# Cross-attention steps of a transformer block: another order of key projections, row maxima, drains and lower parts

### Which function is being tuned?

```python
def _L0_xattn_ref(x, context, Wq1, ...):        # x (16,256,128), context (16,1601,96), 16 heads of 64
    h = _ln(x, g1, be1)
    x = _attn(h, h, Wq1, Wk1, Wv1, Wo1, bo1) + x            # self-attention, 256 keys
    h = _ln(x, g2, be2)
    x = _attn(h, context, Wq2, Wk2, Wv2, Wo2, bo2) + x      # cross-attention, 1601 keys
    h = _ln(x, g3, be3)
    y = h @ Wp + bp
    a, gate = (y[..., :FF_HID], y[..., FF_HID:])
    return a * gelu(gate) @ W2 + b2 + x

def _attn(x, ctx, Wq, Wk, Wv, Wo, bo):
    q, k, v = (x @ Wq), (ctx @ Wk), (ctx @ Wv)              # split into heads
    attn = softmax(einsum('bihd,bjhd->bhij', q, k) * scale)
    return einsum('bhij,bjhd->bihd', attn, v) @ Wo + bo
```

### Which lines change?

In a cross step:

- the first half of the keys of step s + 2 is projected between V3 and S6 rather than after V4, and so are its ring entry, its `key_high` and its `key_low`;
- psO is copied to `osb` by VectorE, right before VectorE adds psM;
- the eight maxima stand behind V5, K1, V0, S3, V1, V2, S5, V3 rather than S0, S1, K1, S2, S3, V1, V2, S5;
- the low part of group 4 goes from VectorE to GpSimd and that of group 5 from GpSimd to VectorE;
- the two transposes inside cross steps 2 and 12 take an entry of the ring rather than psS.

In the self-attention steps, the weight products come in another order and one step sooner at the end, the keys of cross step 0 are projected one step sooner, an early maximum goes from behind the last step into step 13, q parts change order, and the loads of `raw_a` and of the context stand ahead of `raw_b`. The first half of the keys of cross step 1 is projected inside cross step 0.

```diff
-        maxima_at = {"S0": 0, "S1": 1, "K1": 2, "S2": 3, "S3": 4, "V1": 5, "V2": 6, "S5": 7}
+        maxima_at = {"V5": 0, "K1": 1, "V0": 2, "S3": 3, "V1": 4, "V2": 5, "S5": 6, "V3": 7}
-        POOLED, OWN = (0, 1, 3, 5), (2, 4, 6)
+        POOLED, OWN = (0, 1, 3, 4), (2, 5, 6)
...
-        KEYS = (NP + 3, NP + 4, NP + 5)
+        KEYS = (NP + 2, NP + 3, NP + 4)
-        products = [(i // (H // WG), i % (H // WG)) for i in range(2 * H // WG)]
-        later_products = dict(zip([s for s in range(2, NP + 3) if s != TURNED], products))
-        places = [(NS - 2, "end"),
+        products = [(n, r) for n in (1, 0) for r in range(H // WG)]
+        later_products = dict(zip(range(2, NP + 2), products))
+        places = [(NS - 3, "end"), (NS - 2, "end"),
                   (NS - 1, "scores"), (NS - 1, "products"), (NS - 1, "values"), (NS - 1, "end"),
-                  (NS, "products"), (NS, "values"), (NS, "last")]
+                  (NS, "products"), (NS, "values")]
...
 TensorE, cross_step
                 score_tiles(f, s, 0)
-                maxima("S0")
-                if s >= 1:
-                    values(f, s - 1, f.G - 2)
+                if s == 0:
+                    project_k(f, 1, 0)
+                else:
+                    values(f, s - 1, 5)
+                maxima("V5")
                 score_tiles(f, s, 1)
-                maxima("S1")
-                if s >= 1:
-                    values(f, s - 1, f.G - 1)
+                if s:
+                    values(f, s - 1, 6)
                 if more:
                     project_k(f, s + 1, 1)
-                if s in (2, PREPF + 2):
-                    pe.wait_ge(f.s_used, f.C * (s + 1) + maxima_at["K1"])
...
                 maxima("K1")
-                for g in range(2, f.G):
+                for g in range(2, 6):
                     score_tiles(f, s, g)
                     maxima("S%d" % g)
-                    if g == (f.G - 1 if more else 3):
+                    if not more and g == 3:
                         side_products(f, s)
                     values(f, s, g - 2)
                     maxima("V%d" % (g - 2))
+                    if g == 3 and s in turned_at:
+                        ring_free(ring_of["turned", s])
+                        (prepare if s == 2 else ff_transpose)(*((f, 1) if s == 2 else (0,)), turn_bank(s))
                 if s + 2 < NS:
                     project_k(f, s + 2, 0)
+                score_tiles(f, s, 6)
+                if more:
+                    side_products(f, s)
+                values(f, s, 4)
...
 ScalarE, cross_step
                 exps(f, s, 0)
+                if s == 0:
+                    key_high(f, 1, 0)
                 exps(f, s, 1)
-                if s >= 1:
-                    o_out(f, s - 1)
                 if more:
                     key_high(f, s + 1, 1)
...
+                exps(f, s, 4)
+                exps(f, s, 5)
+                if s + 2 < NS:
+                    key_high(f, s + 2, 0)
+                exps(f, s, 6)
                 if more and s >= 1:
                     cross_divided(f, s - 1)
                 if s + 2 < NS:
                     q_high(f, s + 2, slot(f, s + 2))
-                    key_high(f, s + 2, 0)
...
 VectorE, join_values
+                dve.wait_ge(f.av_done, f.G * (s + 1))
+                ...
+                nc.vector.tensor_copy(osb[0:w, :], psO[0:w, :]).then_inc(f.o_sb, 1)
                 dve.wait_ge(f.o_sb, s + 1)
                 nc.vector.tensor_tensor(osb[0:w, :], psM[0:w, :], osb[0:w, :], ALU.add).then_inc(f.o_sum, 1)
...
 VectorE, cross_step
-                maxima(0, 1, 2)
+                if s == 0:
+                    key_low(f, 1, 0)
+                maxima(0)
                 if s >= 1:
                     join_values(f, s - 1)
+                maxima(1)
...
                 if more:
                     key_low(f, s + 1, 1)
-                maxima(3, 4)
+                maxima(2, 3)
                 cross_low(f, s, 2)
...
-                maxima(5, 6, 7)
+                maxima(6, 7)
                 if more:
                     join_max(f, s + 1)
-                cross_low(f, s, 4)
-                if more:
                     max_rows(f, s + 1)
-                cross_low(f, s, 6)
+                if s + 2 < NS:
+                    key_low(f, s + 2, 0)
                 if more and s >= 1:
                     denominators(f, s - 1)
+                cross_low(f, s, 5)
+                cross_low(f, s, 6)
                 if s + 2 < NS:
                     q_low(f, s + 2, slot(f, s + 2))
-                    key_low(f, s + 2, 0)
...
 GpSimd, cross_step
-                if s >= 1:
-                    cross_low(f, s - 1, 5)
...
                 cross_low(f, s, 3)
+                if s == PREPC:
+                    split_keys(f, 1, 2)
+                cross_low(f, s, 4)
```

More of the change, by code:

```diff
@@ L246, in xattn_block @@
         assert len(f2.groups[-1]) == 1 and SC == 4 and SW == JW
-        maxima_at = {"S0": 0, "S1": 1, "K1": 2, "S2": 3, "S3": 4, "V1": 5, "V2": 6, "S5": 7}
+        ff = FeedForward(sem)
+        maxima_at = {"V5": 0, "K1": 1, "V0": 2, "S3": 3, "V1": 4, "V2": 5, "S5": 6, "V3": 7}
         assert sorted(maxima_at.values()) == list(range(f2.C)) and f2.G == 7
-        POOLED, OWN = (0, 1, 3, 5), (2, 4, 6)
+        POOLED, OWN = (0, 1, 3, 4), (2, 5, 6)
         THIRD = (HALF + 2) // 3
@@ L262, in all_keys @@
             return key_count(s, len(FIRST) - 1 if s == 0 else 1)
+        PREPF = NP + 2
+        turned_at = {2: (f2.hT_rdy, 2), PREPF + 2: (ff.h_rdy, 1)}
         ring, ring_of = [], {}
@@ L275, in ring_keys @@
                 ring.append((f2.k_lo, key_count(step, j)))
-        ring_keys(1, 0)
         for step in range(NS):
             ring_scores(step, 0)
+            if step == 0:
+                ring_keys(1, 0)
             ring_scores(step, 1)
             ring_keys(step + 1, 1)
-            for g in range(2, f2.G):
-                ring_scores(step, g)
+            ring_scores(step, 2)
+            ring_scores(step, 3)
+            if step in turned_at:
+                ring_of["turned", step] = len(ring)
+                ring.append(turned_at[step])
+            ring_scores(step, 4)
+            ring_scores(step, 5)
             ring_keys(step + 2, 0)
+            ring_scores(step, 6)
         def low_done(gg):
@@ L291, in low_done @@
             return f2.pl_rdy, len(OWN) * step + OWN.index(g) + 1
-        ff = FeedForward(sem)
         f1.mx_rdy = f1.s_used
@@ L303, in xattn_block @@
         FIRSTQ = PREP2 + 2
-        PREPF = NP + 2
-        KEYS = (NP + 3, NP + 4, NP + 5)
+        KEYS = (NP + 2, NP + 3, NP + 4)
         SECONDQ = NS - 2
@@ L355, in group_of, with turn_bank @@
             return t[0:rows, :] if len(f2.groups[g]) > 1 else tile_of(t, slice(0, rows), 0)
+        def turn_bank(step):
+            return f2.stbuf[ring_of["turned", step] % 2][:, 0:NQ]
         tbank = psS[:, 0:NQ]
@@ L419, in _ @@
             load_x(1)
+            load_raw(raw_a[0], CT, wvT2, ld_raw[1])
+            load_raw(raw_a[1], D, wo2, ld_raw[1])
+            load_ctx(0)
             load_raw(raw_b[0], D, wqT2, ld_raw[0])
@@ L424, in _ @@
                                  wkT2[:, hh * H // 2:(hh + 1) * H // 2, c]).then_inc(ld_raw[0], 16)
-            load_ctx(0)
-            load_raw(raw_a[0], CT, wvT2, ld_raw[1])
-            load_raw(raw_a[1], D, wo2, ld_raw[1])
             sp.wait_ge(f2.kprep, 2)
@@ L772, in self_step @@
                     pe.wait_ge(f.vl_rdy, s + 2)
+                    if s == TURNED:
+                        pe.wait_ge(f.hT_rdy, 2)
                     weight_products(*later_products[s])
@@ L922, in _ @@
             self_values(f1, NS - 1, 1, 1)
-            early_maxima(NS, "last")
             pe.wait_ge(cst_pool, 4)
@@ L928, in _ @@
             project_o(f1, NS - 1, 1, 1)
-            project_k(f2, 1, 0)
             turn_max(f2, 0)
@@ L966, in weight_products @@
             def weight_products(n, r):
-                act.wait_ge(wprod_ps, H // WG * n + r + 1)
+                act.wait_ge(wprod_ps, products.index((n, r)) + 1)
                 heads = slice(WG // 2 * r, WG // 2 * (r + 1))
@@ L1051, in o_out @@
             def o_out(f, s):
+                act.wait_ge(f.av_done, s + 4)
+                act.wait_ge(f.op_ps, 2 * (s + f.L) + 1)
                 w = f.DV + 1
[L1054 to L1062, removed]
                 nc.scalar.activation(osb[0:w, :], psO[0:w, :], ACT.Copy).then_inc(f.o_sb, 1)
@@ L1083, in self_step @@
                     v_high(f, s + 1)
+                if s == FIRSTQ:
+                    q_high(f2, 0, slot(f2, 0))
                 if s + 2 < NS:
                     q_high(f, s + 2, slot(f, s + 2))
-                if s == FIRSTQ:
-                    q_high(f2, 0, slot(f2, 0))
                 if s == SECONDQ:
@@ L1108, in cross_step @@
                 exps(f, s, 0)
+                if s == 0:
+                    key_high(f, 1, 0)
                 exps(f, s, 1)
```

(63 more changed lines are left out.)

### What does the profiler show before the change?

How to read it: one execution, slowest core, us unless ns; L and a number is a source line. 1 busy time by engine, 2 the same in 40 slices (tenths; PEclk the granted TensorE clock), 3 DMA queues, 4 the chain that set the end, 5 groups by cost and what they waited for, 6 DMA issues and landing times.

```text
span 521.4 us, 11943 instructions; the slowest of 8 cores (515.6 to 521.4 us)
## 1 busy us (share of the span) xinstructions
PE 472.8 (91%) x4738; PEld 404.5 (78%) x4738; DVE 348.9 (67%) x488; ACT 339.3 (65%) x499; POOL 322.8 (62%) x352
## 2 busy tenths in 40 slices
PE   7897999888979988999999899999989988999897
PEld 6797998766857767888888788887867866888776
DVE  3795777664777666767677666767777657667335
ACT  2685787551757665766767576676757665767763
POOL 4434998461747554767669876868657553754541
PEclk9998999995899989999999999999999989999999
DMA  7964004200000000000000000000000000000000
GB/s 158 143 121 86 1 1 109 64 3 0 3 0 1 1 1 2 2 1 2 1 1 3 1 2 1 2 2 1 1 1 1 2 1 1 2 1 1 2 2 20
DMA packets 15794, 9.79 MB, mean 19 GB/s; under 512 B 11260, under 2 KB 14460, under 8 KB 15740
## 3 DMA queue, kind: packets, MB, share of 16 engines
q1 hardware_dynamic: 15308, 8.90, 8.4%
q10 hardware_dynamic: 432, 0.14, 0.2%
HBM read 8.77 MB, written 0.26 MB: 17 GB/s over the span
## 4 chain that ended last, share of the span: by engine, by line
PE 54%; DVE 15%; issue 12%; ACT 9%; POOL 8%; DMA 1%; POOLq 0%; SPq 0%; DVEq 0%; ACTq 0%
PE psO L668 16%; DVE mx L1213 6%; PE psS L549 5%; PE psB L605 5%; PE psA L605 5%; PE psM L668 3%; PE psB L693 3%; DVE XL L1259 3%; ACT XH L1049 2%; POOL XL L1688 2%; PE psA L580 2%; ACT K2H L993 2%; ACT osum L1034 2%; PE psA L520 2%; DVE osb L1265 1%
## 5 line engine op out<-in xcount | busy, mean ns | idle before, releaser
L1688 POOL TENSOR_TENSOR XL<-XF,XH 124x1024 fp32r<-124x1024 f32 x64 | 164.8, 2576 | 93.7 <-ACT XH L1049 91.8
L1213 DVE TENSOR_REDUCE mx<-psS 128x2 f32<-128x804 f32 x128 | 127.1, 993 | 78.7 <-PE psS L549 78.7
L1259 DVE TENSOR_TENSOR XL<-XF,XH 124x1024 fp32r<-124x1024 f32 (+1 forms) x48 | 76.1, 1586 | 12.3 <-ACT XH L1049 12.3
L1048 ACT ACTIVATE XF<-psB 124x1024 f32<-124x1024 f32 (+1 forms) x56 | 54.4, 971 | 45.7 <-PE psB L605 45.0
L1048 ACT ACTIVATE XF<-psA 124x1024 f32<-124x1024 f32 (+1 forms) x56 | 54.3, 970 | 38.1 <-PE psA L605 37.5
L549 PE MATMUL psS<-K2H,qH 64*128 64x402 f32 x256 | 53.9, 398 | 21.6 <-DVE mx L1213 9.5
L668 PE MATMUL psO<-XH,cvH 64*97 64x512 f32 x208 | 68.8, 404 | 4.7 <-DVE osb L1265 4.7
L668 PE MATMUL psM<-XH,cvH 60*97 60x512 f32 (+1 forms) x208 | 69.5, 408 | 0.0
L668 PE MATMUL psO<-XL,cvH 64*97 64x512 f32 x208 | 67.0, 396 | 2.0 <-POOL XL L1688 2.0
L668 PE MATMUL psM<-XL,cvH 60*97 60x512 f32 (+1 forms) x208 | 67.1, 396 | 0.0
L668 PE MATMUL psO<-XH,cvL 64*96 64x512 f32 x208 | 66.8, 395 | 0.0
(11 more groups left out here) (245 smaller groups left out, 1274.7 us busy)
## 6 DMA issues: line engine op xcount, KB each, us to landing
c_in<-in_ctxN SPq DMA_DIRECT2D x2, 558.0 KB
wvo<-in_wo SPq DMA_DIRECT2D x1, 512.0 KB, 13.1
raw_b<-in_wqT SPq DMA_DIRECT2D x2, 256.0 KB, 10.3
raw_b<-in_wkT SPq DMA_DIRECT2D x4, 128.0 KB, 7.0
raw_b<-in_wkT SPq DMA_DIRECT2D x8, 64.0 KB, 4.4
raw_a<-in_wo SPq DMA_DIRECT2D x2, 256.0 KB, 5.4
wqk<-in_wp SPq DMA_DIRECT2D x1, 512.0 KB, 4.4
cA_in<-in_ctxT SPq DMA_DIRECT2D x2, 200.5 KB
```

Of the source, the lines that this page charges most:

```text
L1048: nc.scalar.activation(group_of(XF[b], g), src, ACT.Exp).then_inc(f.exp_done, 1)
L1213: nc.vector.tensor_reduce(mx[:, :, :].rearrange("p (h t) c -> p h t c", h=2)[:, :, c % NT, c // NT], halves(psS)[:, :, 0:SW], AX.X, ALU.ma ...
L1259: nc.vector.tensor_tensor(lo, full, f32(hi), ALU.subtract).then_inc(f.pl_rdy, 1)
L1688: nc.gpsimd.tensor_tensor(lo, full, f32(hi), ALU.subtract).then_inc(f.pp_rdy, 1)
```

### How long did it take before?

| | |
|---|---|
| time, median of 3 runs | 523.26 us (522.45 to 524.91) |
| profiled execution | 523.42 us, span 521.4 us on the slowest core |
| spans of the cores | 515.6 to 521.4 us, granted clock 0.971 to 0.987 |
| PE busy | 472.8 us, 91% |
| DVE busy | 348.9 us, 67% |
| ACT busy | 339.3 us, 65% |
| POOL busy | 322.8 us, 62% |

### Did it help?

Run time went down by 4.4%.

The changed kernel takes 500.19 us, median of 4 runs (499.33 to 500.67), against 522.86 us of the kernel before: a ratio of 0.9559, 95% interval 0.9527 to 0.9591, or 22.7 us less. The forecast was 514 us with a range of 508 to 521 us, so the direction held and the size did not.

What follows compares the result with a forecast made beforehand. The prediction took TensorE to bound the cross steps, busy 166.13 of 180 us. Its terms summed as 523.3 - 7.5 - 5.5 + 4.5 - 2 = 512.8 us, taken as 514 us, with 508 to 521 us in 8 of 10 cases.

Steps and rivals of the forecast that it cites:

- the term of 2 us: Transposing in a ring buffer and the moved early maximum should give back 2 us together.
- A premise: TensorE's cross steps: the change can only win idle time, 13.9 of 180 us, and at the change from self- to cross-attention.
- The first maximum: Cross steps: TensorE's wait for the high part of the keys should vanish, about 0.55 us in 14 steps, 7.5 us.
- The joined values: V0 in cross steps: with copy and addition on VectorE behind V6, its wait goes, 0.38 us in 15 steps, 5.5 us.
- Maxima close together: Maxima behind V0 and S3, one score group apart: TensorE should wait about 0.3 us in each step, 4.5 us lost.
- Another wait: Cross steps: the 0.40 us that S2 waits for the exponentials of S1 stays.
- The transposes: Transposing in a ring buffer, priced with the moved early maximum: 2 us won together.
- The self-attention part: Only its moved early maximum was priced, within the 2 us shared with transposing in a ring buffer.

### Why the prediction had the direction right and the size wrong

The forecast was 514 us, from a sum of 512.8 us: 7.5 us won at the first maximum of each cross step, 5.5 us at the joined values, 4.5 us lost to maxima standing close together, 2 us won by the transposes and a moved early maximum. The kernel takes 500.2 us. The main cause of the 22.7 us is that TensorE, which bounds the kernel, waits less, and behind fewer long waits it also runs less often at half clock: on the slowest core 22.6 us of span went, and 11.1 us of them are busy time of the same 4738 matmuls. The gain lies in three places of similar weight: about 8 us of step time in the two cross steps that hold a transpose, 7 us in eleven other cross steps, 5 us at a load in the self-attention steps.

The step that failed is the term of 2 us for the two transposes and the moved early maximum, with nothing for the rest of the self-attention part. Tried alone in the kernel before, the transposes gave 7.2 us and the self-attention part 5.3 us, 12.5 us where 2 were taken; that is most of the 12.6 us between the sum and the result. A premise failed with it: that the change can win only what lies in TensorE's idle time. The other terms came out near in their sum, a forecast gain of 8.5 us against 7.3 us measured in eleven ordinary cross steps, but that is partly luck, since their errors cancel, as shown below.

**The first maximum (7.5 us forecast): the mechanism held, about 5.5 us.** At the start of a cross step TensorE makes the scores from which VectorE takes the first of eight maxima for the next step. The forecast said that the wait of 0.55 us there, for the high part of the keys, needs the keys earlier and the maximum later. Keys earlier alone won nothing (1.0031 of the time before): the same matmul then waited 6.8 us in 13 steps for the low part of the queries, instead of 6.6 us in 12 for the keys. Keys earlier with this one maximum later, behind the value products V5, took 0.9895 of the time before, 0.46 us less in an ordinary step; the waits for a reduction grew, from 5.5 to 7.4 us, and took a part back. The forecast read only the wait that ended last. A second one stood behind it, 0.51 us long where the first was 0.55 us, and the forecast priced the two moves as one without seeing that the keys alone are worth nothing. The later maximum alone, with the keys late, was not tried in the kernel before. The other parts need both moves too: with all eight maxima in their new places but the keys at the end of the step again, the changed kernel took 517.2 us, 17.0 us more, for TensorE then waits 0.8 us in 14 steps for the reduction that joins the maxima; with the maxima back in their old places but the keys early it took 509.1 us.

**The joined values (5.5 us forecast): the mechanism held, the price is open.** TensorE begins the value products of a step only when the sums of the last step are copied out and joined. The 5.5 us were 0.38 us in 15 steps, a mean that holds one wait of 1.7 us near the end of the cross steps; the ordinary step before waited 0.24 us. With the copy made by ScalarE again the changed kernel took 507.2 us, 7.0 us more, and TensorE waited 6.6 us in 15 steps for the sum. That is what the move is worth among the other changes; alone, in the kernel before, it was not tried. VectorE's copy takes 0.69 us, and costs the path nothing that shows: the waits for a reduction are 5.6 us with the copy on ScalarE and 5.9 us with it on VectorE.

**Maxima close together (4.5 us lost, forecast): about 2 us in the ordinary steps.** The listed waits for a reduction, 150 to 495 us, are nearly the same in the kernel before and in the changed one:

```profile
PE psS L549 <- DVE mx L1213: 5.5, 5, 1.7
PE psS L561 <- DVE mx L1220: 5.9, 12, 1.9
```

But two of the five before, 1.7 us each, stood in the steps with a transpose, and moving the transposes alone took them away:

```profile
PE psS L557 <- DVE mx L1216: 2.6, 5, 1.7
```

Against that kernel the changed one waits 3.3 us more. In an ordinary step there was one such wait of 0.14 us, too short for the lists, and now there are two of 0.15 us. One stands where the forecast put 0.3 us, at the maximum behind the scores S3, one score group behind the one before it:

```profile
269.07 0.45 PE L561 MATMUL psS<-K2H,qH 64*128 64x402 f32 x2 [0.15 <-DVE mx L1220]
```

So the loss is there, and half as long in each step as the forecast took. About 2 of the 3.3 us lie in the two steps with a transpose, where the changed kernel waits 1.3 us for a reduction and that one 0.3 us. Another wait, which the forecast held to stay as it was, grew as well: the scores of the third group wait 0.2 to 0.3 us for exponentials where TensorE's matmuls had stood still for 0.06 us. The 0.40 us that the forecast read there were idle time of the weight loads.

**The transposes (part of 2 us forecast): 7 us.** Cross steps 2 and 12 each hold a transpose, which before wrote to the bank psS that the maxima use, and TensorE waited there until ScalarE had read it. The two transposes moved into a ring buffer alone, in the kernel before, gave a ratio of 0.9862 (0.9812 to 0.9913), and their two steps went from 28.0 to 23.3 us. The forecast could have found this in the lengths of the steps: ordinary steps took 22.55 us and none of the other eleven over 24.5 us, these two 28.0, and the difference, 5.5 us each, was what could be won. It was made of four things: TensorE's wait of 1.54 us for ScalarE to read psS; a second wait of 1.72 us, because VectorE's subtraction for the turned queries (normally 0.42 us) overlapped one of GpSimd and took 2.61 us, with reductions behind it that TensorE needed; a granted clock of 0.57 for 4 us, on the slowest core, about 1.7 us of lost speed; and handovers. The holes and the clock don't add up simply: with only the bank put back in the changed kernel, the wait returned at 1.2 us, the clock stayed at 1.00 on all eight cores, and the kernel took 502.6 us, 2.4 us more. That experiment left the new place of VectorE's subtraction, and TensorE came into the transpose from fuller work; which of the two kept the clock up was not tried.

**The self-attention part (the rest of 2 us forecast): 5.3 us.** This part alone in the kernel before took 517.7 us, ratio 0.9901 (0.9873 to 0.9929). Nearly all of it, 5.0 us, lies in self steps 5 to 7, at the order of loads, which the forecast did not look at: on the slowest core GpSimd waited 8.4 us for the context, and TensorE 3.2 us behind it, and then ran at half clock for some 3 us. With the context loaded earlier both waits are gone. That the loads did it, and not the other order of the weight products that came with them, is read from these waits and was not tried alone. Whether the key projections one step sooner and the moved early maximum gave the remaining 0.3 us, or nothing, was not tried alone either.

The parts don't add up exactly: 5.3, 7.2, 5.5 and 7.0 us are 25.0 us, against 22.7 us, and each was measured beside other parts. What the changed split of low parts between VectorE and GpSimd is worth was not tried.

### What carries over to other kernels?

Before pricing a change to a repeated step, list the length of every repetition: what is longer than its neighbours is worth a look, and here two odd steps and one stall at a load gave more than the eleven ordinary steps together. At an instruction that waits, ask what its other operands would make it wait for once the last one comes early; a wait goes only when all of them are early or the instruction is late, so such moves are tried in pairs. And a load that the bottleneck engine never names can still hold it, through an engine that works ahead for it.

### What did the runs show of the hardware?

- A subtraction on VectorE with both inputs in SBUF is held by a GpSimd instruction in flight: 0.42 us became 2.61 us, starting 0.1 us behind GpSimd's and ending 0.27 us behind it. In the changed kernel the same operation still takes 2.31 us, starting 0.36 us behind GpSimd's of 2.39 us and ending 0.28 us behind it. The Trainium skill says so (SBUF — State Buffer, Who interferes with whom): a VectorE instruction with two SBUF inputs contends with a GpSimd one that reads SBUF, and the order in which they are issued decides which of them is blocked. The traces agree for the case in which GpSimd's came first.
- A wait of 1.54 us of TensorE came before a granted clock near 0.5 in both steps with a transpose of the kernel before, on all eight cores, and one of 1.23 us before none in the changed kernel with the bank put back. Before the fall TensorE had been busy 8.55 of 10 us (174 to 184 us) and 1.37 of the next 2; in the other kernel it had been busy without a gap for 10 us, then 2.77 of 4, and kept its full clock. 0.5 is 1.2 GHz, 1.0 is 2.4 GHz. What a hole costs depends on more than its length, as one kernel shows by itself, that with the keys early and the first maximum late: its wait at the transpose is 1.1 us, and from 184 to 188 us the clock was 0.57 on one core and 1.00 on another (cores 0 and 1):

```profile
184.00:188.00 4.00, 3.76 (x26) 3.25 (x26) 1.97 (x3) 1.45 (x2) 1.66 (x4) 0.57 0.02 4
184.00:188.00 4.00, 4.00 (x52) 3.53 (x50) 3.10 (x3) 2.51 (x3) 1.17 (x1) 1.00 0.00 0
```

  This step took 28.5 us on the first core and 25.9 us on the second, so here the fall of the clock cost 2.6 us.
- At the handover from self- to cross-attention, 118 to 130 us, the clock is near half on the slowest core of both kernels. Busy times of the kernel before:

```profile
118.00:130.00 12.00, 10.44 (x45) 7.41 (x46) 5.14 (x12) 2.34 (x6) 1.09 (x2) 0.50 0.00 0
```

and of the changed kernel, its slowest core and its fastest:

```profile
118.00:130.00 12.00, 10.28 (x72) 9.13 (x74) 3.84 (x7) 5.63 (x8) 4.58 (x6) 0.57 0.01 1
118.00:130.00 12.00, 9.24 (x108) 7.57 (x106) 6.26 (x8) 9.28 (x12) 8.89 (x12) 1.00 0.00 1
```

A busy share of 87% over a stretch at clock 0.50 is no sign that TensorE is at its limit. Five of the eight cores of the changed kernel kept their full clock here; the slowest core took 498.8 us and the fastest 493.8 us, so this stretch is the next place to look.
